# Graph attention stage: transposed one-hots by TensorE transposes instead of broadcast node rows

### What does this kernel compute?

```python
def _L1_gnn_ref(x, edge_index, W, att_src, att_dst, bias, gamma, beta):
    xh = (x @ W).reshape(N, H, D)
    a_src = jnp.einsum('nhd,hd->nh', xh, att_src)
    a_dst = jnp.einsum('nhd,hd->nh', xh, att_dst)
    ...
    e = jax.nn.leaky_relu(a_src[src] + a_dst[dst], NEG_SLOPE)
    m = jax.ops.segment_max(e, dst, num_segments=N)
    e = jnp.exp(e - m[dst])
    denom = jax.ops.segment_sum(e, dst, num_segments=N)
    alpha = e / denom[dst]
    msg = xh[src] * alpha[:, :, None]
    out = jax.ops.segment_sum(msg, dst, num_segments=N).reshape(N, H * D) + bias
```

### What does the change do?

The transposed one-hots of a half are now made by five TensorE transposes of the one-hots that VectorE has made anyway, into two PSUM banks, and ScalarE copies them to SBUF in two pieces (512 and 128 columns). The table of node rows in DRAM, its store, its broadcast loads (five rows of 128 for each half) and the two ScalarE passes are gone, as are the second buffer of transposed one-hots and the second bank of logits: the logits matmuls of a half wait until VectorE has read those of the half before. TensorE transposes the half two ahead at the start of a half, before its message matmuls, and makes the logits after them.

```diff
--- before.py
+++ after.py
@@ -136,7 +136,6 @@
         adj = dram("adj", ((PARTS + MORE) * DG, NP))
         tables = [dram(f"table{n}", (NP, 2 * D)) for n in range(2)]
         own_dram = dram("own_dram", (NP, D))
-        node_rows = dram("node_rows", (SB * P, P))
         gat_table = dram("gat_table", (NP, GW))
         rel_table = dram("rel_table", (2 * NP, D))
         spare = dram("spare", (7, D))
@@ -168,7 +167,6 @@
         ones = sb("ones", [P, P])
         ones_last = sb("ones_last", [P, P])
         part = sb("part", [P, 1])
-        part_less = sb("part_less", [P, 1])
         rdeg = sb("rdeg", [P, T])
         st = sb("st", [P, B, 6])
         mv = sb("mv", [P, B, 2])
@@ -290,7 +288,6 @@
 
 
 
-        HOMES = 4
         X_FIRST = 2
         STORE = 4
         X_EARLY = 3
@@ -326,10 +323,6 @@
             rb = sb("rb", [P, B, D], scope=scope)
             tab_b = sb("tab_b", [P, 2 * STORE, 2 * D], F32R, scope=scope)
 
-            nodes = sb("nodes", [P, HOMES, HALF * P], scope=scope)
-            onehot_t2 = sb("onehot_t2", [P, HALF, P], scope=scope)
-
-        onehots_t = [onehot_t, onehot_t2]
         tab_4 = [tab_b[:, n * STORE:(n + 1) * STORE, :] for n in range(2)]
         tab_3 = tbuf[:].rearrange("p j d -> p (j d)")[:, 0:(B - STORE) * 2 * D].bitcast(F32R).rearrange("p (j d) -> p j d", d=2 * D)
 
@@ -360,6 +353,7 @@
 
 
 
+        HOMES = 4
         homes = [ring[:, 0:HALF, :], ring[:, HALF:U, :], tbuf[:, B - HALF:B, :],
                  rb[:, :, :].rearrange("p j d -> p (j d)")[:, D:D + HALF * GW].rearrange("p (u c) -> p u c", c=GW)]
 
@@ -376,7 +370,8 @@
         FREE = BANKS - 1
         BANK_T, BANK_P = 5, 6
         GB = HALF
-        ps_logs = [psum[:, bank, 0:HALF * 2 * HEADS].rearrange("p (u h) -> p u h", u=HALF) for bank in (7, 5)]
+        ps_oh = psum[:, 5:7, :].rearrange("p b (f c) -> p (b f) c", c=P)
+        ps_log = psum[:, 7, 0:HALF * 2 * HEADS].rearrange("p (u h) -> p u h", u=HALF)
 
         PS1, PS2 = psum[:, 7, 0:D], psum[:, 7, D:2 * D]
         PS1_IN, PS2_IN, PST_IN = psum[:, 6, 0:D], psum[:, 6, D:2 * D], psum[:, 7, 0:D]
@@ -514,7 +509,6 @@
                     share("ga", e, "tile_" + role, T if by == T else K, 1 - start)
                 share("ga", "out_3", "sp_tab0", 16 * K)
                 share("ga", "out_40", "sp_own_out0", 16 * ((K + 1) // 2), 16)
-        share("nodes", "out", "sp_params", 16)
         for ph in LOADS:
             if ph != "in":
                 share(ph, "params", "sp_params" if ph in ("ga", "fi") else "params", 16 * NLOADS[ph])
@@ -608,8 +602,6 @@
                 else:
                     share(g, f"rows{r}", f"gathered_half{r}", loads * HALF)
             if g == "gat":
-                for r in range(HOMES):
-                    share("gat", f"nodes{r}", f"stream{r}", 16 * -(-(HALVES - r) // HOMES))
                 for r in range(GT):
                     share("x", f"again{r}", f"stream{r}", 16 * 2)
                 share("x", "more_again", "x_rows_more", 32 * 2)
@@ -840,9 +832,6 @@
                 if c == 7:
                     sp.wait_ge(*ev("tile_out", 16))
                     sp.dma_start(tile_row, tile_row_dram.rearrange("s p -> (s p)").unsqueeze(0)).then_inc(sem("tile_row"), 16)
-                if c == 10:
-                    sp.wait_ge(*ev("edge_f", 2))
-                    sp.dma_start(node_rows.rearrange("(s p) c -> p s c", p=P), edge_f[:, 1, :, :]).then_inc(sem("nodes_out"), 16)
 
             dense(0, tile_row_in)
             for p in (1, 2):
@@ -862,14 +851,6 @@
             sp.dma_start(acc[:, 0:LAST_AT, :], tiled(gat_table)[:, 0:LAST_AT, :]).then_inc(sem("self_rows"), 16)
             sp.wait_ge(*ev("l2_logits", T + 1))
             params(sp.dma_start, "ga")
-
-            def node_rows_in(n, r):
-                if not isinstance(n, int) or n >= HOMES:
-                    sp.wait_ge(*ev("oh_t", n + 1))
-                sp.dma_start(nodes[:, r, :], node_rows[bass.ds(n * HALF, HALF), :].rearrange("h c -> (h c)").unsqueeze(0)
-                             .broadcast_to([P, HALF * P])).then_inc(sem(f"gat_nodes{r}"), 16)
-
-            by_halves(sp, node_rows_in)
             sp.wait_ge(*ev("mm", U + STEPS))
             for k in range(2):
                 sp.dma_start(rbs[k], rows(res, k)).then_inc(sem("ga_r"), 16)
@@ -1545,29 +1526,37 @@
 
             pe.wait_ge(*ev("dst_tab", 1))
 
-            def logits(n, r, tiles):
-                pe.wait_ge(*ev("oh_t", n + (HOMES + 1)))
-                if not isinstance(n, int) or n >= 2:
-                    pe.wait_ge(*ev("z_less", n - 1))
+            def onehots_T(n, r):
+                pe.wait_ge(*ev("onehot", n * HALF + (ONEHOTS[GAT] + HALF)))
                 for v in range(HALF):
-                    last = nc.tensor.matmul(ps_logs[r % 2][:, v, :], onehots_t[r % 2][:, v, :],
+                    last = nc.tensor.transpose(ps_oh[:, v, :], onehot[:, r * HALF + v, :], ident[:])
+                last.then_inc(sem("oh_T"), 1)
+
+            def logits(n, tiles):
+                pe.wait_ge(*ev("oh_t", n + 1))
+                if not (isinstance(n, int) and n == 0):
+                    pe.wait_ge(*ev("z_less", n))
+                for v in range(HALF):
+                    last = nc.tensor.matmul(ps_log[:, v, :], onehot_t[:, v, :],
                                             dst_tab[:, bass.ds(tiles[v], 1), :].rearrange("p t h -> p (t h)"),
                                             start=True, stop=True)
                 last.then_inc(sem("log_mm"), 1)
 
             def gat_half(n, r, tiles):
                 ahead = not isinstance(n, int) or n + 2 < HALVES
-                pe.wait_ge(*ev("onehot", n * HALF + (ONEHOTS[GAT] + HALF)))
+                if ahead:
+                    onehots_T(n + 2, (r + 2) % 4)
                 for v in range(HALF):
                     pe.wait_ge(*ev("msg", n * HALF + (v + 1)))
                     pe.wait_ge(*ev("summed", n * HALF + (v + 1)))
                     nc.tensor.matmul(psum[:, v, 0:GW], onehot[:, r * HALF + v, :], homes[r][:, v, :],
                                      start=True, stop=True).then_inc(sem("mm"), 1)
                 if ahead:
-                    logits(n + 2, (r + 2) % 4, tiles)
+                    logits(n + 2, tiles)
 
             for n in range(2):
-                logits(n, n, half_words(nc.tensor, regs, n, 1)[0])
+                onehots_T(n, n)
+                logits(n, half_words(nc.tensor, regs, n, 1)[0])
 
             by_halves(pe, gat_half, lambda n, count: half_words(nc.tensor, regs, n + 2, count) if not isinstance(n, int) or n + 2 + count <= HALVES else
                        half_words(nc.tensor, regs, n + 2, count - 2) + [None] * 2)
@@ -1846,14 +1835,10 @@
                 act.wait_ge(*ev("mm", U + STEPS * g if static else n * HALF + (U + STEPS * g - 3 * HALF)))
                 nc.scalar.copy(idx_slot[:, r * HALF:(r + 1) * HALF], idx[:, bass.ds(n * HALF, HALF)]).then_inc(sem("idx_ready"), 1)
 
-            def make_onehots_t(n, r):
-                act.wait_ge(*ev(f"gat_nodes{r}", n * 4 + (16 - 4 * r)))
-                nc.scalar.activation(nodes[:, r, :], nodes[:, r, :], ACT.Square, bias=part_less[:, 0:1]).then_inc(sem("oh_square"), 1)
-                if not isinstance(n, int) or n >= 2:
-                    act.wait_ge(*ev("log_mm", n - 1))
-                act.wait_ge(*ev("oh_square", n + 1))
-                nc.scalar.activation(onehots_t[r % 2][:].rearrange("p v c -> p (v c)"), nodes[:, r, :], ACT.Relu,
-                                     bias=ones[:, 0:1], scale=-1.0).then_inc(sem("oh_t"), 1)
+            def take_onehots(n):
+                act.wait_ge(*ev("oh_T", n + 1))
+                nc.scalar.copy(onehot_t[:, 0:4, :], ps_oh[:, 0:4, :])
+                nc.scalar.copy(onehot_t[:, 4:HALF, :], ps_oh[:, 4:HALF, :]).then_inc(sem("oh_t"), 1)
 
             def weights(n, r):
                 act.wait_ge(*ev("z_less", n + 1))
@@ -1862,7 +1847,7 @@
                 nc.scalar.activation(homes[r][:, :, D:GW], z_under[:], ACT.Exp, scale=-1.0).then_inc(sem("edge_w"), 1)
 
             def gat_half(n, r):
-                for ahead, f in ((3, lambda: put_indices(n + 3, (r + 3) % 4, GAT, idx_by_dst)), (2, lambda: make_onehots_t(n + 2, (r + 2) % 4)),
+                for ahead, f in ((3, lambda: put_indices(n + 3, (r + 3) % 4, GAT, idx_by_dst)), (2, lambda: take_onehots(n + 2)),
                                  (1, lambda: weights(n + 1, (r + 1) % 4))):
                     if not isinstance(n, int) or n + ahead < HALVES:
                         f()
@@ -1872,7 +1857,7 @@
             act.wait_ge(*ev("zs_clamped", 1))
             nc.scalar.activation(w_self[:], w_self[:], ACT.Exp).then_inc(sem("w_self"), 1)
             for n in range(2):
-                make_onehots_t(n, n)
+                take_onehots(n)
             weights(0, 0)
             by_halves(act, gat_half)
 
@@ -2143,8 +2128,6 @@
             dve.wait_ge(*ev("iota", 6))
```

(7 more changed lines are left out.)

### Where does the old version spend its time?

The page is one execution under the profiler, slowest core; times in us unless marked ns, Lnnn a source line. Parts: engine busy times, 40 slices in busy tenths (PEclk is TensorE's granted clock), DMA queues, the critical chain, the costliest instruction groups (busy, mean ns, idle before and its releaser), DMA issues.

```text
span 7443.5 us, 105646 instructions
## 1 busy us (share of the span) xinstructions
PE 6191.2 (83%) x26609; PEld 4803.6 (65%) x26610; DVE 3420.2 (46%) x9380; ACT 2090.9 (28%) x5163; POOL 2169.0 (29%) x2472
## 2 busy tenths in 40 slices
PE   5888899999999999666666668999999956766776
PEld 3443478778887787555555556888777845555555
DVE  8876676641111222466666664322233334444444
ACT  2899600000000111222222222222333321222212
POOL 2000100010001111466666631000111126666664
PEclk8987799999999999777777779999999978888877
DMA  4777777787788777544444429778866643333332
GB/s 153 256 259 268 281 278 264 272 320 280 279 290 331 263 249 253 176 129 129 129 128 127 128 75 342 275 272 313 298 225 236 230 134 102 100 99 99 100 101 72
DMA packets 612190, 1547.34 MB, mean 208 GB/s; under 512 B 74359, under 2 KB 237666, under 8 KB 611939
## 3 DMA queue, kind: packets, MB, share of 16 engines
q1 hardware_dynamic: 483795, 1169.79, 44.6%
q0 software_dynamic: 128160, 374.31, 16.4%
HBM read 1240.32 MB, written 304.41 MB: 208 GB/s over the span
## 4 chain that ended last, share of the span: by engine, by line
PE 58%; DVE 15%; issue 10%; another core or an unknown queue 7%; DMA 4%; DVEq 3%; ACT 3%; SPq 1%; ACTq 1%; POOL 0%; POOLq 0%
PE psum L1375 35%; PE psum L1222 4%; PE psum L1660 4%; DVE acc L2617 3%; PE psum L1632 3%; PE psum L1524 2%; DMA slab<-adj 2%; PE psum L1644 2%; DVE hot_j L2346 2%; ACT staged L1741 2%; DVE ring L2639 2%; PE psum L1564 1%; PE psum L1217 1%; DVE onehot L2608 1%
## 5 line engine op out<-in xcount | busy, mean ns | idle before, releaser
L1375 PE MATMUL psum<-X,slab 128*128 128x512 f32 x12495 | 3117.8, 404 | 86.1 <-DVE g_x L2426 45.2
L1375 PEld LDWEIGHTS psum<-X,slab 128*128 128x128 f32 x12495 | 2354.1, 191 | 620.0 <-DVE g_x L2426 110.5
L2617 DVE TENSOR_TENSOR acc<-acc,psum 128x264 f32 (+1 forms) x1660 | 702.3, 423 | 977.7 <-remote 366.8
L1046 POOL DMA_DIRECT2D table<-s_tab x147 | 80.3, 546 | 1938.8 <-DVE s_tab L2100 1938.8
L1524 PE MATMUL psum<-hot_j,hot_key 128*128 128x392 bf16 x1592 | 535.7, 407 | 112.9 <-ACT psum L1730 64.3
L1564 PE MATMUL psum<-ring,onehot 128*128 128x264 f32 x840 | 338.6, 547 | 233.9 <-DVE ring L2639 226.9
L1137 POOL DMA_INDIRECT ring<-gat_table,idx_slot x420 | 419.0, 998 | 239.1 <-ACT idx_slot L1847 118.1
L1137 POOL DMA_INDIRECT ring<-rel_table,idx_slot x420 | 416.3, 991 | 247.2 <-ACT idx_slot L1847 131.6
L1524 PEld LDWEIGHTS psum<-hot_j,hot_key 128*128 128x128 bf16 x1592 | 227.3, 146 | 402.7 <-issue 369.6
L1699 ACT COPY s_hT<-psum 128x256 f32<-128x256 f32 x273 | 101.8, 373 | 1220.0 <-PE psum L1217 1220.0
L2346 DVE TENSOR_SCALAR hot_j<-iota_j,node_tabs 128x392 bf16<-128x392 bf16 x1592 | 410.3, 319 | 68.0 <-PE psum L1524 67.8
(11 more groups left out here) (425 smaller groups left out, 7928.3 us busy)
## 6 DMA issues: line engine op xcount, KB each, us to landing
slab<-adj SPq DMA_DIRECT2D x383, 1344.0 KB, 6.3
slab<-adj SPq DMA_DIRECT2D x313, 896.0 KB, 5.7
adj<-staged SPq DMA_DIRECT2D x808, 196.0 KB, 1.9
X<-table SPq DMA_DIRECT2D x32, 1792.0 KB, 12.8
nodes<-node_rows SPq DMA_DIRECT2D x166, 320.0 KB
table<-s_tab POOLq DMA_DIRECT2D x196, 256.0 KB, 3.2
own_dram<-s_out POOLq DMA_DIRECT2D x147, 128.0 KB, 5.3
g_own<-own_dram POOLq DMA_DIRECT2D x21, 896.0 KB, 7.6
```

The costliest lines, as they stand in the source:

```text
L1375: last = nc.tensor.matmul(sums_of(j), slab[:, slab_at(c), u, j * P:(j + 1) * P], X[:, x_at(p, d), :], start=(d == 0), stop=(d == KT - 1))
L2617: V.tensor_tensor(a, a, psum[:, bank, 0:w], ALU.add).then_inc(sem("summed"), 1)
```

### How long did it take before?

| | |
|---|---|
| median of 3 runs | 7445.22 us (7441.56 to 7445.66) |
| profiled execution | 7445.22 us, span 7443.5 us |
| TensorE / VectorE / ScalarE / GpSimd busy | 83% / 46% / 28% / 29% |
| DMA | 1547.34 MB, mean 208 GB/s |
| software queue / hardware queue share of 16 engines | 16.4% / 44.6% |

### What happened to the run time?

Run time went up by 0.6%.

The changed kernel takes 7487.62 us (median of 4, 7482.51 to 7490.05) against 7443.39 us before (median of 4, 7436.28 to 7445.66): ratio 1.006, 95% interval 1.0043 to 1.0078. It is slower by 44 us, though the hardware queue moves 55 MB less and ScalarE is busy 147 us less.

A forecast was written before the change was run, and what follows sets the result against it. The gathers were taken to set the attention stage's pace, 7.8 us a half, with TensorE's rise to 6.7 us still under it; a net gain of 83 x 0.4 = 33 us gave 7412 us, range 7290 to 7550 us.

The forecast's parts named there:

- the gathers set the pace in a stage where no engine is full: Attention gather stage: five gathers at 0.95 us plus issue gaps, landing and index hand-over set 7.8 us a half.
- the hand-over of the indices: Attention stage: the index copy that lets the next gather go, counted between gathers as part of their pace.
- lighter DMA shortens the landing behind the wait: Attention stage: dropping the 320 KB broadcast load shortens gather landing, a guessed net 0.4 us per two halves, 33 us.
- the last stage: Gathers through the same loop without node rows or transposed one-hots, at 7.9 us a half; read as gathers' pace.
- the stand-still absorbs most of the reordering: Attention stage: the 3.2 us wait per two halves of index copy and first accumulation covers most of the reordering.
- The rival that I had named: Attention stage: transposes and late logits in series, 1.38 us a half; half exposed 115 us more, 7560 us; slower given 0.33.
- The size of the transposes: TensorE in the attention stage: five added transposes, about 1.38 us a half if they cost what the logits do.

### Why was the prediction wrong?

The prediction was 7412 us, faster by 33 us than the 7445 us known then; the kernel is slower by 44 us (ratio 1.006, 1.0043 to 1.0078), at 7487.6 us inside the stated range of 7290 to 7550. The sign was wrong, and that the time lies in the range is its width, not the mechanism.

**The main cause.** The change makes ScalarE wait for TensorE at the copies of the transposed one-hots, in every half. The attention stage has pauses in which GpSimd waits for ScalarE's index copy, and that copy waits for TensorE's message matmuls. Before, ScalarE had made its transposed one-hots from loaded node numbers without TensorE, and at the end of a pause the index copy was the first thing it did. Now the copies wait for the same end of pause, and with the exponentials they run first: 1.10 us from release to index copy, where there were 0, and a pause of 4.00 us where there were 2.92 (one pause of each kernel; the medians are 3.76 and 2.98). TensorE's logits matmuls wait for the copies in turn.

What shows it is one wait added to the kernel before. All test kernels carry two bounds on waits in another stage, which alone cost 0.1% (7412.6 us, ratio to before on the same chip 1.0013). With the five transposes into an unused bank and nobody waiting for them the kernel is at 1.0022 of before (1.0012 to 1.0031); with ScalarE's unchanged passes made to wait for them it is at 1.0208 (1.0191 to 1.0225). That one wait costs 1.9%, with a pause of 5.19 us, as the passes are longer (1.66 us) than the copies (0.86 us). In the changed kernel itself the wait can't be taken away, so that it is the cause there too is read from its profile and from the other parts measured alone, each in the kernel before: no node loads 1.0004, transposes that nobody waits for 1.0022, one logits bank 1.0017. Their combination was not run.

**Not shown is by which way the wait costs the time:** by the late index copy, or by TensorE standing at the logits until the copies are done (107 us of 400 in the first profile of the changed kernel). With the index copy put ahead of the copies the median pause fell to 2.15 us, yet the kernel took 7511 us, no less than the 7497 us without that; TensorE then stood at the logits in nearly every half. With the exponentials put ahead of the copies it took 7477 us. So a longer pause alone doesn't give the loss.

**That the gathers set the pace in a stage where no engine is full, held.** With the node loads gone, or the transposes added, or one logits bank, GpSimd kept the pattern of ten gathers and a pause, and the times were within 0.1% of the kernel with only the bounds. I had counted the hand-over of the indices to that pace; it is the part that the change made longer.

**That lighter DMA shortens the landing behind the wait, 0.4 us per two halves or 33 us, was the step that gave the sign, and it failed.** With only the loads away the DMA share fell from 0.47 to 0.33 and the time by 4 us (7409.0 against 7412.6), within its uncertainty. I had seen that the last stage, without such loads, runs at the same 7.9 us a half; that was the evidence against a gain, and I read it only as evidence for the gathers' pace. The Trainium skill (Perfetto Trace Analysis, Per-instruction lifecycle) warns that the final descriptor of a hardware-queue DMA, which updates the semaphore, can add a surprisingly long delay, above all when it writes to HBM; no run here shows such a delay changed by the lighter load.

**That the stand-still absorbs most of the reordering was the step that hid the loss, and it failed too.** I took idle time as cover for new work. It covers work that can run during it. The copies can't: they wait for the same thing that ends it, so their time lands behind it, ahead of the index copy. I counted ScalarE's work as a sum (1.66 us removed, 0.86 added) and not what each piece waits for. In 400 us of the changed kernel's first profile the first copy stood still for 247 us, up to 10.3 us at once.

**The rival that I had named, transposes and late logits in series with the messages, had the right sign and half of the mechanism.** It put the cost on TensorE's own work: but the transposes alone cost 7 us and the single logits bank 1 us, both against the bounds alone. The logits do come late in the changed kernel, only not by TensorE's work but because they wait for ScalarE's copies. The size of the transposes was off as well: 0.98 us a half in place of 1.38, which mattered nothing.

**What the loss is made of.** In profiles near the timed medians the attention stage went from 1275 us (bounds alone) to 1349 us (changed kernel with the bounds); 31 of the 74 us are pauses, 24 are shorter waits of GpSimd ahead of a gather, and 19 are longer gather instructions, which unchanged kernels also show between chips (the two profiles are of two chips). So the pauses and waits explain 55 us directly, against 69 us of loss on the changed kernel's chip, of which the bounds are 10 by their own run.

**What stays open** is what holds the pause itself. In one pause of each kernel, TensorE's message matmuls are over by the profile 3.9 us (before) and its transposes 8.0 us (after) before the engines that wait for them start, and they start when the DMA engines fall silent. The Trainium skill (Perfetto Trace Analysis, Per-instruction lifecycle) says that the reported end of a TensorE instruction is an estimate, and that its semaphore update comes only after PSUM's acknowledgement; the trace agrees in so far as the reported ends can't be when the waiting engines were let go. Why the update should come so late, and in some halves only, no run here shows. Also open is what picks the ten or fifteen gathers between pauses: the changed kernel did both, and its one profile with mostly fifteen was 39 us faster than its median.

### What carries over to other kernels?

An idle stretch is cover only for work that doesn't wait for what ends it. Before moving a producer to another engine, list for each engine in order what its next instructions wait for, and look at the instruction that restarts the slowest queue (here a 0.2 us index copy): a new wait ahead of it in the same engine can lengthen the kernel even if the engine's busy time falls by 40%. Moving that one instruction to the front need not win the time back, as here, when another engine waits for what was put behind it. And a second stage that runs at the same pace without the suspected load is a ready-made experiment; read it before forecasting a gain.

### What did the runs show of the hardware?

- Waiting engines can start long after TensorE's matmuls are over by the profile: 3.9 us in the kernel before, 8.0 us in the changed one (transposes shown as over at 3506.45, their copy started at 3514.44), though ScalarE had stood idle for 9.92 us. In these stretches the releaser is given as "remote". In the kernel before with the bounds no DMA packet was under way at any of the 80 releases, and the last had ended 0.5 us before (median).
- The pattern is strict: 79 runs of exactly ten gathers in each of the kernels with ScalarE free of TensorE, whether the DMA share was 0.33 or 0.47.
- 820 extra 128x128 fp32 transposes, 0.81 us for five, cost 7 us in 7413 in a stage where TensorE was busy 71% of the time without them; the granted clock of the stretch from 3400 to 3800 us was 0.79 with them and 0.69 without, and the message matmuls in it took 200 us in place of 221.
